# Four column tiles instead of two for the values' products of the top-32 attention, with half of the result copied across 64 partitions

## The diff under test

Before, `values` finished the small query tile and then did the large one, both in the two 32-partition strips of the result that belong to the two heads. Now it goes through the key blocks once, and takes for each block the small tile's two products and then the large tile's two; the large tile's go to the other two strips, 64 partitions away, in the columns that it had before. Key blocks beyond the small tile have only the large tile's two products. The number of matmuls, their shapes and their data are the same. ScalarE copies the two tiles out with two instructions of 64 x 128 instead of one of 64 x 256, the second of them from 64 partitions to the other 64.

```diff
@@ PE, values(p)
-                    for col, first, tile in ((0, 0, lo), (P, lo + 1, hi)):
-                        for kb in range(tile + 1):
+                    for kb in range(hi + 1):
+                        for side, first, tile in ((0, 0, lo), (1, lo + 1, hi)):
+                            if kb > tile:
+                                continue
                             for hh in range(2):
                                 h = 2 * dh + hh
-                                rows = slice(32 * (h % 4), 32 * (h % 4) + 32)
-                                mm = pe.matmul(r[rows, col:col + P], vall0[:, kb, VC * h:VC * h + 32],
+                                row = 32 * (h % 4 ^ 2 * side)
+                                mm = pe.matmul(r[row:row + 32, side * P:side * P + P],
+                                               vall0[:, kb, VC * h:VC * h + 32],
                                                prT0[:, hh, first + kb, :], start=(kb == 0), stop=(kb == tile))
@@ ScalarE, values(p)
-                    rows = slice(64 * (dh % 2), 64 * (dh % 2) + 64)
+                    rows, across = (slice(64 * (dh % 2 ^ side), 64 * (dh % 2 ^ side) + 64) for side in range(2))
                     r = filled(("v", b, p))
-                    act.activation(oall0[rows, dh // 2, :].rearrange("p (t n) -> p t n", n=P)[:, lo:hi + 1:hi - lo, :],
-                                   r[rows, 0:2 * P].rearrange("p (t n) -> p t n", n=P), ACT.Copy).then_inc(s_re, 1)
+                    act.activation(oall0[rows, dh // 2, lo * P:lo * P + P], r[rows, 0:P], ACT.Copy)
+                    act.activation(oall0[rows, dh // 2, hi * P:hi * P + P], r[across, P:2 * P], ACT.Copy)\
+                       .then_inc(s_re, 1)
```

## The program it belongs to

```python
q, k, v = (heads(h @ W.T + b) for W, b in ((Wq, bq), (Wk, bk), (Wv, bv)))   # 4 x 16 x 1024 x 16
scores = jnp.where(causal, neg_inf, jnp.einsum('bhqd,bhkd->bhqk', q, k) / math.sqrt(D_HEAD))
vals, idx = jax.lax.top_k(scores, K_S)                                      # K_S = 32
masked = jnp.put_along_axis(jnp.full_like(scores, -jnp.inf), idx, vals, axis=-1, inplace=False)
attn = jax.nn.softmax(masked, axis=-1)
out = jnp.einsum('bhqk,bhkd->bhqd', attn, v)                                # the change is here
y = out.transpose(0, 2, 1, 3).reshape(b, n, D_MODEL) @ Wo.T + bo
...
# then: expert layer, dense attention of 64 features, attention of 16 features, expert layer
```

## Where the time went without the edit

| what | value |
|---|---|
| median of 3 executions | 5687.8 us (5683.09 to 5690.61) |
| profiled execution, its time | 5691.37 us |
| profiled execution, its span | 5689.6 us |
| TensorE busy | 4430.2 us (78%) |
| VectorE busy | 4031.5 us (71%) |
| ScalarE busy | 2708.4 us (48%) |
| GpSimd busy | 1902.9 us (33%) |
| TensorE granted clock, mean | 0.868 |
| first and last `values` matmul | 114.1 and 4673.2 us |

### One profiled run, no edit

The page is one execution under the profiler, slowest core; times in us unless marked ns, Lnnn a source line. Parts: engine busy times, 40 slices in busy tenths (PEclk is TensorE's granted clock), DMA queues, the critical chain, the costliest instruction groups (busy, mean ns, idle before and its releaser), DMA issues. The chain is left out here.

```text
span 5689.6 us, 81186 instructions
## 1 busy us (share of the span) xinstructions
PE 4430.2 (78%) x29253; PEld 2819.8 (50%) x29253; DVE 4031.5 (71%) x8431; ACT 2708.4 (48%) x5983; POOL 1902.9 (33%) x1563
## 2 busy tenths in 40 slices
PE   4554568998677678999777688999877687999776
PEld 2333345666434454666533454666633454666334
DVE  6999957988788646888787746888788655323630
ACT  2444424766245543666445451666435461554333
POOL 2566612444323420444242440344332431000001
PEclk7666679999789799999878888999978798999888
DMA  3000001100301120101121112100031211110312
GB/s 129 12 12 20 7 23 29 26 21 23 60 13 66 49 101 22 21 21 26 41 40 37 67 56 76 24 21 21 20 56 18 89 32 53 26 22 20 63 70 70
DMA packets 175483, 228.29 MB, mean 40 GB/s; under 512 B 84304, under 2 KB 129080, under 8 KB 171584
## 3 DMA queue, kind: packets, MB, share of 16 engines
q1 hardware_dynamic: 167152, 205.85, 13.8%
q0 software_dynamic: 6144, 16.79, 0.9%
q10 hardware_dynamic: 1792, 0.46, 0.0%
HBM read 169.06 MB, written 49.95 MB: 38 GB/s over the span
## 5 line engine op out<-in xcount | busy, mean ns | idle before, releaser
L1620 DVE MAX8 vals<-work 128x8 f32<-128x128 f32 (+7 forms) x1536 | 1082.9, 746 | 0.2
L2028 POOL TENSOR_SCALAR keep<-ssb,vals 128x128 bf16<-128x128 f32 (+7 forms) x512 | 875.4, 1722 | 0.0
L1637 DVE MATCH_REPLACE8 work<-vals,work 128x128 f32<-128x128 f32 (+7 forms) x1024 | 752.3, 742 | 0.0
L2015 POOL TENSOR_TENSOR pool_step<-ones 128x2 f32<-128x2 f32 x256 | 49.6, 194 | 2066.6 <-DVE vals L1620 2064.6
L493 PE MATMUL ring<-ident,pr 128*128 128x128 f32 x2031 | 430.8, 333 | 390.0 <-POOL pr L2033 348.4
L613 PE MATMUL pA<-SC 128*128 128x512 f32 (+3 forms) x1536 | 615.0, 510 | 73.3 <-ACT SC L1304 37.1
L2033 POOL TENSOR_TENSOR pr<-keep,pr 128x128 f32<-128x128 bf16 (+7 forms) x512 | 647.8, 1287 | 0.0
L1620 DVE MAX8 vals<-ssb 128x8 f32<-128x128 f32 (+7 forms) x512 | 361.3, 747 | 287.6 <-ACT ssb L1229 287.5
L1780 DVE TENSOR_REDUCE nmax<-pA 128x1 f32<-128x512 f32 (+7 forms) x512 | 384.4, 751 | 242.8 <-PE pA L614 241.0
L493 PEld LDWEIGHTS ring<-ident,pr 128*128 128x128 f32 x2031 | 295.7, 171 | 525.2 <-POOL pr L2033 373.3
L1241 ACT ACTIVATE prT<-ring 128x512 f32<-128x512 f32 (+1 forms) x675 | 336.0, 500 | 352.5 <-PE ring L493 351.5
(11 more groups left out here) (277 smaller groups left out, 8454.1 us busy)
## 6 DMA issues: line engine op xcount, KB each, us to landing
SC<-in_w SPq DMA_DIRECT2D x64, 512.0 KB, 7.0
stage<-parts SPq DMA_DIRECT2D x384, 64.0 KB, 2.4
parts<-SC SPq DMA_DIRECT2D x72, 256.0 KB, 2.8
SC<-parts SPq DMA_DIRECT2D x144, 128.0 KB, 7.7
SC<-inverse_sums SPq DMA_DIRECT2D x56, 256.0 KB, 4.2
SC<-in_wqkv SPq DMA_DIRECT2D x32, 384.0 KB, 3.0
rows_out<-SC SPq DMA_DIRECT2D x92, 128.0 KB, 1.7
SC<-rows_in SPq DMA_DIRECT2D x20, 512.0 KB, 3.9
```

The lines of the kernel that those rows point to most:

```text
L1620: m = v.max(vals0[:, y, i, 8 * n:8 * n + 8], src[:, lo:hi])
L1637: done[i] = cht.mark(v.match_replace(out=work0[:, lo:hi], in_to_replace=vals0[:, y, i, 8 * n:8 * n + 8], in_values=src[:, lo:hi], imm_valu ...
L2028: pool.tensor_scalar(keep0[:, lo:hi], ssb0[:, p % 2, lo:hi], vals0[:, p % 2, i, TOPK - 1:TOPK], None, ALU.is_ge).then_inc(s["k"], 1)
```

## Measured

Change in run time: -0.95%.

The kernel takes 5632.5 us (median; 5630.4 to 5635.0) beside 5689.2 us of the kernel before on the same chip: the ratio of the two is 0.9905, 95% interval 0.9892 to 0.9917, 56.7 us less. The profiled execution has a span of 5628.6 us; TensorE is busy for 4329.7 us (before 4430.2), ScalarE for 2728.0 us (before 2708.4), VectorE and GpSimd as before. The mean granted clock is 0.870 (before 0.868).

A forecast was written before the change was run, and what follows sets the result against it. It took in-order TensorE as the bound beside the foreground, partly limited by VectorE and GpSimd. Of 64 us saved, six tenths (38 us) less about 3 for copies gave 35 us less: 5652 us, range 5622 to 5682 us.

The forecast's parts named there:

- The overlap itself: In the background's products on TensorE, four column tiles run side by side, saving 0.53 us of a group's 1.9 us.
- The feared opposite: Interleaved accumulating products don't overlap on TensorE, and 17 us of copies land on the path: 5705 us; slower had chance 0.08.
- The copies: ScalarE's two copies take 0.16 us more a group, 17 us in all, mostly in its idle time; about 3 us counted.
- The start without foreground: Before 540 us, where VectorE is nearly always busy, the change was given no gain.
- 107 groups and 64 us: Between 540 and 4680 us, about 107 groups of products each get 0.60 us shorter, 64 us in all.
- six tenths of the saved time: Beside the foreground, 38 of the 64 us saved on TensorE lie on the path; VectorE and GpSimd limit part of the stages.

## Afterwards

### Why the gain came, and why it was larger than predicted

**The main cause.** The products of the two query tiles stream at the same time in four column tiles instead of two (a column tile is the part of TensorE that makes one strip of 32 partitions of the result). So a group of products takes 0.22 us for each key block of the large tile instead of for each block of both: 1.96, 1.74, 1.52 and 1.30 us, where every group took 2.16 us. Over the 96 groups that run beside foreground work that is 58 us of TensorE's time, and the kernel became 56.7 us faster. With the interleaved order alone, in the two old strips and with each product overwriting, the groups stayed at 2.16 us and the time at a ratio of 0.9998. With the new strips alone, tile after tile, 36 of the 58 us of TensorE's time and about half of the gain came (28 us). With ScalarE's copy cut in two alone, nothing changed (1.0002). So it takes the strips for the overlap at all, and the order for the rest of it. That 58 and 56.7 us nearly agree is partly chance, as the stretches below show.

The Trainium skill (TensorEngine Tiling (Array Packing), Theoretical Speedup) gives up to four times for a dimension of at most 32. The traces agree as far as two column tiles against four go: 54 ns for each instruction in two, 26 ns in four.

**The overlap itself** was predicted rightly: 0.53 us a group at the high clock, by the neighbouring stage that spreads the inverse sums, which in the kernel before already ran 32 such instructions in four column tiles in 1.08 us. The feared opposite, that interleaved accumulating products would not overlap, didn't happen.

**The copies** were predicted to cost about 3 us; with the copy cut in two alone the kernel took between 5 us less and 6 us more, so a cost that small is neither shown nor excluded. The same page of the Trainium skill (PSUM Bottleneck) warns that copies of results out of PSUM may become the limit once TensorE is several times faster. Here they did not: ScalarE sat idle before these copies for 220 us beside the foreground before and for 166 us after, and two copies of 0.27 us behind a group of at most 1.96 us still end sooner than one copy of 0.38 us behind a group of 2.16 us.

**The start without foreground** was predicted to give nothing, and it gave hardly anything: before the first foreground stage 30 us of products' time (110.6 to 80.2 us) went away, and the foreground's first products started 4 us sooner (at 757.7 and 753.6 us); VectorE is busy for 667 of the 757 us. But the prediction ended that part at 540 us instead of about 757, so it counted 107 groups and 64 us where 96 groups and 58 us were to be had.

**What was mis-sized is what the saved time is worth.** The prediction took six tenths of the saved time as on the path, because VectorE and GpSimd limit part of the stages: 38 us, and 35 us less in all. Measured were 56.7 us. In the sum over all stretches six tenths are about what came: of 57 us less of products, 21 us came back as idle TensorE time, and 36 us stayed. But that is luck, since the share is another one in each kind of stretch; and TensorE's other work became 20 us shorter, 16 of them in the stages behind the dense attention, a term that the prediction didn't have:

- *The dense attention* gave 27 us for 26 us of products, one for one. TensorE is busy for nine tenths of it (429 of 471 us), and its 42 us of idle time in a stretch moved by 1 us at most when the groups became shorter, or when products that nobody reads were put behind ScalarE's release in the old kernel; those made the stretches 4.5 to 7.7 us longer for 9.3 us of TensorE's time, while ScalarE was released as before. So it is TensorE's occupancy that counts there, not how early ScalarE gets the result. VectorE's 403 busy us, unchanged, don't set this stretch's length.
- *In the stages behind*, of 31 us less of products 19 came back as more idle TensorE time, which leaves four tenths if all of it is put down to the products. But TensorE's other work also became 16 us shorter there, with its instructions unchanged, as the granted clock rose from 0.85 and 0.86 to 0.87 in the first two stretches. Taken together, 48 us less of TensorE's time made these stretches 29 us shorter. Which part of the idle time belongs to which is not shown.

The 16 us are more than the scatter between traces: in the stages behind, the other work took 1629 us in the kernel before, 1635 us with the order alone and 1633 us with the copy cut in two alone, all three with groups of 2.16 us, and 1613 us in the changed kernel.

How the clock moves is seen in one place, in a dense attention. Behind a wait for ScalarE of 1.68 us, the kernel before runs the next work at 0.63 of the clock on average, that is partly at 1.2 GHz (timeline, then the window's granted clock):

```profile
1152.45 0.33 PE L622 MATMUL ring<-ident,SC 128*128 128x128 f32 x1 [1.68 <-ACT SC L1304]
1152.71 1.62 PE L633 MATMUL ring<-SC 128*64 128x128 f32 x20
1154.27 1.12 PE L493 MATMUL ring<-ident,pr 128*128 128x128 f32 x4
...
1155.60 1.06 PE L493 MATMUL ring<-ident,pr 128*128 128x128 f32 x4
```

```profile
1152.40:1157.00 4.60, 4.55 (x33) 3.50 (x33) 4.60 (x9) 2.28 (x8) 0.42 (x1) 0.63 0.00 0
```

The same instructions after the same wait of 1.68 us in the changed kernel, at the full 2.4 GHz:

```profile
1146.42 0.33 PE L625 MATMUL ring<-ident,SC 128*128 128x128 f32 x1 [1.68 <-ACT SC L1308]
1146.68 1.31 PE L636 MATMUL ring<-SC 128*64 128x128 f32 x20
1147.92 0.66 PE L493 MATMUL ring<-ident,pr 128*128 128x128 f32 x4
...
1148.64 0.60 PE L493 MATMUL ring<-ident,pr 128*128 128x128 f32 x4
```

```profile
1146.40:1149.30 2.90, 2.88 (x32) 2.37 (x33) 2.90 (x7) 1.54 (x6) 0.58 (x1) 1.00 0.00 0
```

The piece from the first of these lines to the foreground's next matmul, at 1156.99 and 1149.35, took 4.5 us; it now takes 2.9 us, without any change to it. With the order alone and with the copy cut in two alone, the clock falls to 1.2 GHz at the same piece as in the kernel before.

**What stays open.** Why the clock came out higher in the stages behind is not shown, and it is no steady benefit of shorter groups. With products that nobody reads making each group 0.58 us longer it was higher too (0.86 in the stages behind the first dense attention, where the kernel before had 0.85); with the large tile's later blocks left out it was lower (0.84), and those stages gained no more although their products fell by another 13.5 us. It also stays open how much of the gain in these stages comes from ScalarE's earlier release: lengthening TensorE's occupancy alone by about 10 us cost only 1.4 and 2.4 us there, shortening occupancy and release together by about 12 us brought 14.6 and 11.8 us.

### What to carry to other kernels

Where a matmul has an output of 32 partitions, look for a second independent accumulation to put into the idle column tiles, and issue the two block by block; another stage of the same kernel that already uses four tiles gives the price. What the saved time is worth is read by stretch, from TensorE's idle time in windows between the same instructions: where it was busy for nine tenths here, all of it counted; in the other stages a part of it: four to six tenths when the groups became shorter, by how the clock's part is taken, and two tenths when they became longer. A change of the clock can be a term of its own: here TensorE's other work took some 16 us less with it, beside 57 us in all. An added copy behind the products cost nothing measurable here, where its engine waited for them anyway.

### What the runs showed that was not expected

- Products to other strips start before earlier ones are done even without interleaving, but only about two key blocks' worth, eight instructions, are hidden: tile after tile the groups took 1.95, 1.75, 1.76 and 1.76 us, against 2.16 us in the same strips. In a group with a small tile of four blocks, instructions start in pairs 0.11 us apart; the large tile's first pair starts 0.47 us into the group, while three pairs of the small tile, which stand earlier in the program, start only after it (by the rhythm of the starts: 16 fit the small tile's, 20 the large one's). For a small tile of one or two blocks the order doesn't matter. It also makes products behind a group cheaper than their own length: with one to four blocks of unread products in the idle strips, these and the group took 2.16, 2.20, 2.42 and 2.63 us together.
- A copy by ScalarE from 64 partitions to the other 64 took 0.27 us, as did the one that stays on its partitions.
- Extra TensorE work came with a higher clock, and cost less than its length: with three to six blocks of unread products behind each group, TensorE was held 58 us longer beside the foreground (28 in the dense attention, 30 behind it), its other work there became 28 us shorter, and the kernel took 21 us more. The mean granted clock of a whole execution was 0.880 to 0.883 in all five executions of that kernel, 0.867 to 0.872 in all those of the kernel before, and 0.852 to 0.856 in the four with the large tile's later blocks left out. The changed kernel's, 0.868 to 0.870, stayed where it was before.
